# Gate products of the routed experts as three products of f32r parts, with the storage, the key clearing and the value order around them

**Profile.** How to read it: one execution, slowest core, us unless ns; L and a number is a source line. 1 busy time by engine, 2 the same in 40 slices (tenths; PEclk the granted TensorE clock), 3 DMA queues, 4 the chain that set the end, 5 groups by cost and what they waited for, 6 DMA issues and landing times. The chain is left out here.

```text
span 2754.9 us, 46385 instructions
## 1 busy us (share of the span) xinstructions
PE 2469.7 (90%) x13728; PEld 1466.1 (53%) x13729; DVE 1283.5 (47%) x2618; ACT 946.0 (34%) x1474; POOL 633.9 (23%) x959
## 2 busy tenths in 40 slices
PE   4788998988998999898998999894699999999998
PEld 2444555555555555555555555553366666666665
DVE  5645656655565565555566456555122212122211
ACT  1243444343443443334344344441122222222222
POOL 0011211231132123113113212314322222222222
PEclk9799999799899889979989998996799999999999
DMA  3322223132133212313312223214222222222222
GB/s 123 85 71 80 52 72 110 42 104 93 41 89 108 65 50 92 114 41 97 101 40 86 89 78 104 59 59 170 56 45 45 44 45 44 45 45 44 44 45 32
DMA packets 122780, 196.18 MB, mean 71 GB/s; under 512 B 14400, under 2 KB 80576, under 8 KB 121824
## 3 DMA queue, kind: packets, MB, share of 16 engines
q1 hardware_dynamic: 94512, 158.92, 19.6%
q0 software_dynamic: 25776, 33.84, 7.3%
q10 hardware_dynamic: 2304, 1.05, 0.1%
HBM read 99.11 MB, written 94.64 MB: 70 GB/s over the span
## 5 line engine op out<-in xcount | busy, mean ns | idle before, releaser
L626 ACT ACTIVATE shared<-ring 128x1024 f32<-128x1024 f32 (+3 forms) x768 | 612.7, 810 | 911.6 <-PE ring L1196 724.1
L785 DVE TENSOR_REDUCE maxima<-ring 128x2 f32<-128x1024 f32 (+3 forms) x768 | 706.6, 952 | 401.4 <-PE ring L1183 281.8
L1183 PE MATMUL ring<-KT,QT 96*128 96x512 f32 (+3 forms) x1536 | 501.9, 424 | 105.7 <-DVE maxima L785 69.6
L531 POOL TENSOR_SCALAR_AFFINE_SELECT shared<-shared 128x256 f32<-128x256 f32 x512 | 208.3, 410 | 1404.6 <-ACT shared L626 1348.5
L1196 PE MATMUL ring<-QT,KT 100*128 100x512 f32 (+3 forms) x1536 | 497.5, 412 | 23.3 <-DVE maxima L785 8.3
L1482 PE MATMUL ring<-shared,xT 128*128 x1088 | 514.8, 596 | 1.2 <-DVE work L1439 0.7
L1234 PE MATMUL OB<-shared,V 128*32 128x256 f32 (+2 forms) x4864 | 418.6, 410 | 15.7 <-POOL shared L531 11.0
L1183 PEld LDWEIGHTS ring<-KT,QT 96*128 96x128 f32 x1536 | 267.9, 206 | 259.4 <-DVE maxima L785 141.9
L1383 POOL DMA_INDIRECT out<-rows x136 | 211.3, 1554 | 597.0 <-DVE rows L1446 575.9
L1196 PEld LDWEIGHTS ring<-QT,KT 100*128 100x128 f32 x1536 | 265.0, 208 | 121.8 <-issue 30.4
L1439 DVE TENSOR_TENSOR work<-work,ring 128x512 f32<-128x512 f32 x136 | 93.5, 687 | 475.0 <-PE ring L1482 475.0
(11 more groups left out here) (148 smaller groups left out, 1611.8 us busy)
## 6 DMA issues: line engine op xcount, KB each, us to landing
split_qk<-shared SPq DMA_DIRECT2D x96, 512.0 KB, 3.7
QT<-split_qk SPq DMA_DIRECT2D x64, 384.0 KB, 4.0
KT<-split_qk SPq DMA_DIRECT2D x128, 192.0 KB, 4.4
rows<-routed SPq DMA_DIRECT2D x136, 129.0 KB, 2.1
xin<-x SPq DMA_DIRECT2D x16, 512.0 KB, 4.5
shared<-x SPq DMA_DIRECT2D x8, 1024.0 KB, 6.6
out<-shared SPq DMA_DIRECT2D x8, 1024.0 KB, 6.3
shared<-gate_w SPq DMA_DIRECT2D x4, 1024.0 KB, 4.9
```

Source lines behind the costliest of these rows:

```text
L531: pool.affine_select(out=diagonal, in_=diagonal, compare_op=ALU.is_ge, fill=0.0, base=0, pattern=[[0, 2], [1, P]], channel_multiplier=-1). ...
L626: act.activation(probs[kt % 3][:, :, lo:hi], scores_pair(use.bank, hi - lo), ACT.Exp, scale=float(HD) ** -0.5).then_inc(s_act, 1)
L785: dve.tensor_reduce(maxima[:, :, qt, piece], scores, AX.X, ALU.max).then_inc(s_dve, 1)
L1183: last = pe.matmul(use.bank[:, j * 512:j * 512 + n], QT[par][0:ROWS, qt * P:(qt + 1) * P], KT[par][j][0:ROWS, lo:hi], start=True, stop=not ...
```

**Starting point.**

| what | value |
| --- | --- |
| device time, median of 3 | 2757.57 us |
| profiled execution: its time, its span | 2756.67 us, 2754.9 us |
| busy: TensorE, VectorE, ScalarE, GpSimd | 2469.7, 1283.5, 946.0, 633.9 us |
| granted TensorE clock, mean | 0.928 |
| TensorE busy and clock, 0 to 60 us | 22.49 us, 0.94 |
| TensorE busy and clock, 300 to 1000 us | 638.48 us, 0.91 |
| TensorE busy and clock, 1000 to 1980 us | 836.50 us, 0.89 |
| TensorE busy and clock, 2180 to 2700 us (experts) | 520.00 us, 1.00 |
| first row loads of the experts; their first transposition | 1947.61 us; 1949.76 us |
| GpSimd's last scatter of the routing: start, length | 1942.45 us, 0.97 us |
| rows added to the output, issue to landing, median | 3.8 us |

**Task.**

```python
def _L0_attn_ref(x, qkv_w, qkv_b, out_w, out_b):
    ...
    qkv = (x @ qkv_w + qkv_b).reshape(b, s, 3, h, hd)
    q, k, v = (qkv[:, :, 0], qkv[:, :, 1], qkv[:, :, 2])
    logits = jnp.einsum('bqhd,bkhd->bhqk', q, k)
    causal_mask = jnp.triu(jnp.ones((s, s), bool), 1)
    logits = jnp.where(causal_mask, -jnp.inf, logits) * scale
    att = jax.nn.softmax(logits, axis=-1)
    out = jnp.einsum('bhqk,bkhd->bqhd', att, v).reshape(b, s, d)
    return out @ out_w + out_b

def _L0_ffn_ref(x, router_scale, router_w, gating_w, linear_w, per_expert_scale):
    ...
    logits = jnp.dot(r_in, router_w).astype(jnp.float32)
    probs = jax.nn.softmax(logits, axis=-1)
    _, top_k_idx = jax.lax.top_k(logits, K)      # K = 2
    ...
    gate0 = jnp.einsum('bld,ehd->bleh', x, gating_w[:, 0])
    gate1 = jnp.einsum('bld,ehd->bleh', x, gating_w[:, 1])
    act = jax.nn.gelu(gate0) * gate1             # HID = 512
    out = jnp.einsum('bleh,ehd,ble->bld', act, linear_w, combine)

x = x + _L0_attn_ref(_layernorm(x), ...)
x = x + _L0_ffn_ref(_layernorm(x), ...)
```

**Change tried.** Each gate product `x @ w` of float32 becomes `high(x) @ high(w) + high(x) @ low(w) + low(x) @ high(w)` of f32r operands. The high parts of the gate weights are made by ScalarE at the end of attention and routing, into an arena that held the keys, queries and other tiles of attention; the low parts are made by VectorE in place of the weights, behind the experts' tables. In the experts the high part of the turned rows is ScalarE's copy, as before, and VectorE makes the low part. A small activation asks for gelu's table ahead of the second block. The key tiles are cleared by GpSimd, no longer by VectorE. The first batch's preparation is ordered by kind (all transpositions, all query and key products, all values). There are four buffers of probabilities instead of three (the fourth in `work`), and the values of two key tiles are taken together. The router's logits come in four parts. The last batch's normalised rows have a place of their own in `work`, so that the wait for the scatters of the batch before is later.

```diff
+        arena = sb("arena", [P, 8 * TILES])
...
+        high_w, low_w = ([at(f"{part}_w{c}", [P, E, 2 * HID], base + c * E * 2 * HID * 4) for c in range(DC)]
+                         for part, base in (("high", arena_at), ("low", shared_at)))
...
+        probs.append(work[:, 0:2])
+        last_rows = [work[:].rearrange("p a n -> p (a n)")[:, 0:NT * ROW].rearrange("p (t n) -> p t n", t=NT), rows[1]]
...
-        VALUES_AT = {0: 6, 1: 7, 3: 0, 5: 1, 7: 2, 9: 3, 10: 4, 11: 5}
+        VALUES_AT = {1: (6, 7), 5: (0, 1), 9: (2, 3), 11: (4, 5)}
...
-        ROUTER_AT, RANK_AT = (6, 9), (7, 8)
+        LOGITS_AT, RANK_AT = {(6, 6 + m): m for m in range(HALF)}, (7, 8)
...
+        GATE_PARTS = [((0, 0), (0, 4), (0, 6), (1, 0)), ((0, 2), (1, 2)), ((1, 4), (1, 6))]
...
+                for i in range(4):
+                    for j in range(2):
+                        link(pool.memset(KT[i][j][:].bitcast(F32), 0.0))
...
-                    values_before = kt - 3 if kt >= 3 else (-2, -1, -3)[kt]
-                    act.wait_ge(s_pv, 3 + g * NT + values_before + 1)
+                    act.wait_ge(s_pv, 4 + g * NT + kt - 3)
...
+                def gate_high(group):
+
+                    act.wait_ge(s_wg[group], 16 * GATE_LOADS[group])
+                    for c, e in GATE_PARTS[group]:
+                        act.activation(high_w[c][:, e:e + 2], wg[c][:, e:e + 2], ACT.Copy).then_inc(s_whigh, 1)
...
                 for m in range(HALF):
                     copy_to(turned_all, Use(B, None, None, "aturn", m), m)
+                gate_high(0)
+                gate_high(1)
                 for m in range(HALF):
                     copy_to(turned_all, Use(B, None, None, "hturn", m), m)
                 router_exps(B - 1)
+                gate_high(2)
+                act.activation(first_gelu[:], ident[:, 0:1], ACT.Gelu_apprx_tanh)
...
-                dve.wait_ge(s_listed, B)
                 for t in range(NT):
-                    normalise_rows(t)
+                    normalise_rows(t, last_rows)
...
                 for k in range(TOP):
-                    place(B - 1, k)
+                    if k == 0:
+                        dve.wait_ge(s_listed, B)
+                        dve.sem_inc(s_dve_passed, 1)
+                    place(B - 1, k, last_rows)
...
+                done = 0
+                for group in GATE_PARTS:
+                    for c, e in group:
+                        done += 1
+                        dve.wait_ge(s_whigh, done)
+                        dve.tensor_tensor(low_w[c][:, e:e + 2], wg[c][:, e:e + 2], high_w[c][:, e:e + 2].bitcast(F32),
+                                          ALU.subtract).then_inc(s_wlow, 1)
...
-                            if u in VALUES_AT:
-                                kt = VALUES_AT[u]
+                            for kt in VALUES_AT.get(u, ()):
...
+                def low_x(i, r):
+                    dve.wait_ge(q_xtc, i + 1)
+                    dve.tensor_tensor(x_low[:, :, r % 2], TB[:, 0:D].rearrange("p (c m) -> p c m", c=DC),
+                                      x_high[:, :, r % 2].bitcast(F32), ALU.subtract).then_inc(q_xl, 1)
...
-                        last = pe.matmul(gate_banks[r % 2][n][:, 0:HID], xT[:, c, r % 2], w,
-                                         start=(c == 0), stop=(c == DC - 1))
+                        high, low = (w[c][:, ds(e, 1), n * HID:(n + 1) * HID].rearrange("p a h -> p (a h)")
+                                     for w in (high_w, low_w))
+                        summed = gate_banks[r % 2][n][:, 0:HID]
+                        pe.matmul(summed, x_high[:, c, r % 2], high, start=(c == 0), stop=False)
+                        pe.matmul(summed, x_high[:, c, r % 2], low, start=False, stop=False)
+                        last = pe.matmul(summed, x_low[:, c, r % 2], high, start=False, stop=(c == DC - 1))
```

More of the change, by code:

```diff
@@ L101, in preln_attention_then_routed_ffn, with at @@
         TILES = NT * D
+        shared_at = (nc.sbuf_base + 31) // 32 * 32
         shared = sb("shared", [P, 12 * TILES])
+        arena_at = (nc.sbuf_base + 31) // 32 * 32
+        arena = sb("arena", [P, 8 * TILES])
+        def at(name, shape, offset):
+            return nc.alloc_sbuf_tensor_at(name, shape, F32R, offset=offset)
         v_all = shared[:, 0:2 * TILES].rearrange("p (t n) -> p t n", n=D)
@@ L119, in preln_attention_then_routed_ffn @@
         out_bias = sb("out_bias", [P, D])
[L120 to L125, removed]
+        KT = [[at(f"KT{i}_{j}", [P, S], arena_at + (2 * i + j) * S * 4) for j in range(2)] for i in range(4)]
+        QT = [at(f"QT{i}", [P, S], arena_at + (8 + i) * S * 4) for i in range(4)]
+        xin = arena[:, 12 * S:14 * S].rearrange("p (t d) -> p t d", t=NT)
+        V = [arena[:, 14 * S + i * 512:14 * S + (i + 1) * 512].rearrange("p (t j n) -> p t j n", t=NT, j=2) for i in range(2)]
+        OT = arena[:, 15 * S:15 * S + 4 * P]
+        xn = arena[:, 15 * S + 4 * P:16 * S].rearrange("p (r d) -> p r d", r=2)
+        x_high, x_low = (sb(f"x_{part}", [P, DC, 2, P], F32R) for part in ("high", "low"))
         shifts = sb("shifts", [P, 2, 2, NT], F32R)
         shift_rows = sb("shift_rows", [4 * NT, P], F32R)
-        OT = sb("OT", [P, 4 * P])
         work = sb("work", [P, 3, 2 * HID])
+        probs.append(work[:, 0:2])
         rows = [sb(f"rows{k}", [P, NT, ROW]) for k in range(TOP)]
+        last_rows = [work[:].rearrange("p a n -> p (a n)")[:, 0:NT * ROW].rearrange("p (t n) -> p t n", t=NT), rows[1]]
         ident = sb("ident", [P, P])
@@ L157, in preln_attention_then_routed_ffn @@
         zero_row = sb("zero_row", [P, ROW])
+        first_gelu = sb("first_gelu", [P, 1])
         tail_f = sb("tail_f", [P, E])
@@ L168, in preln_attention_then_routed_ffn @@
         OB = [pb(f"OB{i}", 512) for i in range(2)]
-        s_wq = sem("weights_in"); s_wg = sem("gate_weights_in")
-        s_const = sem("constants_made"); s_dconst = sem("vector_constants")
+        s_wq = sem("weights_in"); s_wg = [sem(f"gate_weights_in{n}") for n in range(3)]; s_wl = sem("linear_weights_in"); s_whigh = sem("gate_high_parts"); s_wlow = sem("gate_low_parts")
+        s_const = sem("constants_made"); s_dconst = sem("vector_constants"); s_keys = sem("key_tiles_cleared")
         s_x = [sem(f"x_half_in{n}") for n in range(2)]; s_res = sem("residual_in"); s_resb = sem("residual_biased")
@@ L243, in slot_uses @@
                         uses.append((name, at(s, u)))
-                if (s, u) == ROUTER_AT:
-                    uses.append(("logits", 0))
+                if (s, u) in LOGITS_AT:
+                    uses.append(("logits", LOGITS_AT[s, u]))
                 if (s, u) == RANK_AT:
@@ L275, in preln_attention_then_routed_ffn @@
         SEQUENCES, COUNTS, ENDINGS = {}, {}, {}
-        first = [use for h in range(2) for use in (("xturn", 2 * h), ("xturn", 2 * h + 1), ("qk", 2 * h),
-                                                   ("qk", 2 * h + 1), ("v", 2 * h), ("v", 2 * h + 1))]
+        first = [(name, n) for name in ("xturn", "qk", "v") for n in range(HALF)]
         first += [("max", c) for c in range(STEPS)] + [("qm", 0)]
@@ L289, in preln_attention_then_routed_ffn @@
         final = [("o", 0)] + [(name, m) for name in ("aturn", "add", "hturn") for m in range(HALF)]
-        final += [("logits", 0), ("rank", 0)]
+        final += [("logits", m) for m in range(HALF)] + [("rank", 0)]
         FINAL, FINAL_COUNTS, _ = count_uses(
@@ L415, in sequence, with load_gates @@
                         slot(b, s, before, behind)
-                def load_gates(c, first, last):
+                def load_gates(group, c, first, last):
                     sp.dma_start(wg[c][:, first:last],
                                  gate_w[c * P:(c + 1) * P, first:last].rearrange("p e g h -> p e (g h)"))\
-                        .then_inc(s_wg, 16)
+                        .then_inc(s_wg[group], 16)
                 def load_linear(c):
                     sp.dma_start(wl[:, c], linear_w[:, c * P:(c + 1) * P, :].rearrange("e p d -> p e d"))\
-                        .then_inc(s_wg, 16)
+                        .then_inc(s_wl, 16)
                 for n in range(4):
                     store_split(0, n)
-                sp.wait_ge(s_dconst, 1)
+                sp.wait_ge(s_keys, 1)
                 for n in range(2):
@@ L439, in _ @@
                 sp.wait_ge(s_v, (B - 1) * PAIRS)
-                load_gates(0, 0, 2)
-                load_gates(0, 4, 8)
+                load_gates(0, 0, 0, 2)
+                load_gates(0, 0, 4, 8)
                 sp.wait_ge(s_dve, before_sequence("dve", B - 1))
-                load_gates(1, 0, 2)
+                load_gates(0, 1, 0, 2)
                 sequence(B - 1, True, False)
                 sp.wait_ge(s_v, G)
-                load_gates(0, 2, 4)
-                sp.wait_ge(s_pv, 3 + G * NT)
-                load_gates(1, 2, 4)
+                load_gates(1, 0, 2, 4)
+                sp.wait_ge(s_pv, 4 + G * NT)
```

(106 more changed lines are left out.)

21 lines of the change are left out of this document (11 added, 10 removed).

**Estimate beforehand.** The experts, 136 tiles in about 800 us, were taken as bound by TensorE. Sum: 2757 - 109 (gate products) + 4 (preparation) - 5 (start) - 10 (grouped values), about 2637 us; range 2595 to 2700 us in 8 cases of 10.

**After the run.** Run time went down by 3.7%.

The changed kernel took 2657.32 us (median of 4 executions, 2655.11 to 2659.93) against 2754.44 us before (median of 4). The ratio is 0.9628, with a 95% interval of 0.9606 to 0.965: 3.7% faster. The profiled execution's span is 2658.2 us against 2754.9 us, so the traces differ by 96.7 us.

| stage, from the trace | before | after | difference |
| --- | --- | --- | --- |
| start to the first slot's turned output | 127.7 us | 104.8 us | -22.9 |
| from there to the last slot's turned output (64 slots less one) | 1742.4 us | 1748.2 us | +5.8 |
| last slot's output to the last batch's logits | 38.6 us | 26.8 us | -11.8 |
| logits to the experts' first transposition | 41.1 us | 48.1 us | +7.0 |
| experts, to the end | 805.1 us | 730.3 us | -74.8 |

A forecast was written before the change was run, and what follows sets the result against it.

The forecast's parts named there:

- the gate products: In the experts, twelve f32r records replace eight float32 ones, freeing 0.8 us a tile, 109 us for 136 tiles.
- the grouped values: In attention, grouping saves changes of the array's shape on TensorE, some 10 us over 64 slots.
- the start: At the start, VectorE loses the clearing of the keys: about 5 us gained.
- A record of 512 columns: In the experts' gate products, an f32r record estimated at 0.21 to 0.26 us, its weight load hidden.
- the serial addition to the output: In the experts, 3.8 us to landing, about 0.9 us from its releaser; stays narrowly under the new 5.0 us tile.
- The preparation of the parts: Between the blocks, VectorE's eight low parts take 19 us in all, to 1948 us, costing 0 to 4 us.
- ScalarE's six early copies: Between the blocks, they may delay the last routing by a few more us.

**Why the prediction was right on the whole, and where it was off.**

The prediction said 2637 us, 2595 to 2700 us, faster; measured were 2657.32 us. The way and the main cause are as forecast: the experts were bound by TensorE, and three f32r products of parts cost it less than one float32 product. With float32 products put back and all else kept, the kernel took 2731.93 us, 1.4% faster than before instead of 3.7%, and the experts took 804.8 us, as before the change (805.1 us), instead of 730.3 us. That the total came within 20 us is in part luck. The two traces differ by 96.7 us where 120 us were forecast: the gate products gave 34 us less than forecast, and the grouped values' 10 us don't show, but the start and the last batch's routing gave 18 and 12 us more. Point by point:

- **The gate products, forecast at 109 us, gave 75 us in the experts.** This is the term that was mis-sized most, for two reasons, this one and the next. A record of 512 columns was put near the lower end of 0.21 to 0.26 us, without a reason for that end, which gave 0.8 us less a tile and a tile of 5.0 us; it starts every 0.23 us, where a float32 record took 0.43 us. Twelve for eight save 0.68 us of a tile's 5.81 us at most, and TensorE's order alone needs 5.17 us, as the changed kernel with eight row buffers instead of four showed, with TensorE busy for 450 of 450 us.
- **What else bounds a tile was read too narrowly.** The prediction weighed only the serial addition to the output, and said that it stays below the new tile, narrowly. It does: with one product of three left out and eight row buffers the additions followed one another at 4.64 us, and with two chains of additions, each waiting only for the one before the last, the experts took 728.7 us against 730.3 us. The limit that came next was the turn of the four row buffers, from a load over the work of later tiles to the landing of the addition, which the next load of that buffer waits for. With one product of three left out, the experts took 725.1 us with four buffers and 643.2 us with eight. In the changed kernel four buffers add 0.09 us a tile to TensorE's 5.17 us: eight with all products took the experts from 730.3 to 716.1 us. Some 0.04 us of it stands at every fourth tile, where the loop turns, and may be the loop's, which eight buffers make twice as long.
- **The preparation of the parts, forecast at 0 to 4 us, cost 7 us, by another way.** The eight subtractions took 17.7 us, near the 19 us forecast, and were done before the experts' rows were loaded. What they did was slow GpSimd: eight scatters beside them took 1.9 to 2.2 us each instead of 0.97 us, and with the float32 products, which need no subtractions, the stage from the logits to the experts was back at 40.3 us from 48.1 us. ScalarE's six early copies, which were feared, ended at 1868.09 us, before its first copy of the turned rows at 1873.66 us.
- **The start, forecast at 5 us, gave 22.9 us.** The prediction put 5 us on VectorE's clearing of the keys without working it out from rows; the trace has twenty clearings at 1.19 us each ahead of the first normalisation, all in the path, and TensorE's first work moved from 33.05 to 15.86 us. At the first scores the gain is 20.5 us; whether the first batch's new order gave what came on top was not tested by itself.
- **The grouped values, forecast at 10 us, stay open.** With the values one key tile at a time the ratio was 0.9653 (0.9597 to 0.9709) against 0.9628 (0.9606 to 0.965), some 7 us; attention itself differs by 26 us from one execution to another, so neither 10 us nor nothing is ruled out.
- **The last batch's routing was not counted as a gain and gave 11.8 us.** VectorE had sat idle for 8.78 us until the scatters of the batch before were through; rows with a place of their own let it normalise at once. In the two traces the normalisation begins 10.1 us sooner after the last slot's output, and the logits come 1.8 us sooner after the normalisation began, so the logits in parts can have given little; neither was tested by itself.

**What to carry to other kernels.**

When a bound engine is made faster, list what else has to come round once in its new period: not only the longest chain of one kind, but the whole turn of each buffer, from load to release, divided by the number of buffers. Test it by taking more work off the bound engine than the change does: if the time stays, the next limit lies right beneath. An engine that is idle in a tail can still cost time there, by what its work does to a neighbour that is on the path.

**What the runs showed of the hardware.**

A subtraction on VectorE with both operands and the result in SBUF, 128 x 2048, doubled the time of GpSimd's indirect DMA instructions beside it, from 0.97 to 1.9 us. From one scatter's start to the next it was then 2.20 us, and one subtraction took 17.70 / 8 = 2.21 us, as if each scatter were held until the subtraction under way had ended. The kernel before has one such scatter too, which began 0.13 us after a shorter instruction of that kind:

```profile
1924.70 1.28 DVE L1074 TENSOR_TENSOR work<-work,xin 1x1088 f32<-1x1088 f32 x1
1924.83 2.00 POOL L512 DMA_INDIRECT routed<-rows,slot_index  x1 [0.30 <-issue]
```

The Trainium skill, "SBUF — State Buffer", section "Who interferes with whom", says that a VectorE instruction with two SBUF inputs contends with a GpSimd instruction that reads SBUF; this trace agrees, if the scatter, which takes its offsets from SBUF, is counted as one. The same section of the Trainium skill reports a probe in which such an instruction did not stall a DMA, and infers as the reason that it takes only the read interface that VectorE and GpSimd share, while the making of descriptors needs the write interface. Here the DMA instructions did take twice as long; whether their reading of offsets or their making of descriptors was held, no run tells apart.

VectorE was slowed in its turn at the start of the changed kernel, where GpSimd clears the keys while VectorE normalises. The timelines of VectorE, before:

```profile
32.16 0.73 DVE L755 TENSOR_SCALAR xn<-xin,n_moments,n_rstd 128x256 f32<-128x256 f32 x2 [0.34 <-DVE n_rstd L713]
```

and after:

```profile
16.99 1.81 DVE L775 TENSOR_SCALAR arena<-arena,n_moments,n_rstd 128x256 f32<-128x256 f32 x2 [1.27 <-PE ring L1135]
```

Two normalised tiles took 0.73 us alone and 1.45 to 1.87 us beside the clearing. Later in the changed kernel, with the clearing over, the same line takes 0.40 us for one tile, so the new place of the rows is not the cause.

An addition of 128 rows to HBM by an indirect DMA, each waiting for the one before, went at 4.64 us a piece in the kernel with one gate product of three left out and eight row buffers, with 3.8 us from issue to landing. The last three of that kernel followed at some 3.55 us; why was not tested.
